# Stacking the keys by twelve SBUF-to-SBUF transfers per batch instead of a round trip through a DRAM buffer

## The chip, the cores and the metric

One Trainium2 chip; the kernel runs on 8 cores, each with its own query tokens of all eight batches. The metric is the device time of the slowest core in microseconds (us), as a median of several runs.

## The reference, cut to what matters

```python
h = layernorm(x) * (1 + ca) + sa            # x: 8 batches x 512 tokens x 128 channels
c_kv = h @ W_dkv.T
q = h @ W_dq.T @ W_uq.T                     # 16 heads of 8
attn = softmax(causal(q k_eff c_kv / sqrt(8)))
x = x + ga * (attn c_kv v_eff)
h = layernorm(x) * (1 + cb) + sb
for xt in batches:                          # a gated recurrence over the batch axis
    f, i, g = sigmoid(xt wf + c uf + bf), sigmoid(xt wi + c ui + bi), tanh(xt wc + c uc + bc)
    c = f * c + i * g
x = x + gb * tanh(h wo + c uo + bo)
```

## The kernel before

The work is a pipeline over eight batches, run in slots s = -4 to 7. In slot s TensorE makes keys, values and queries of batch s+4, the row scores of batch s+2 (from which VectorE takes the maxima), the scores of batch s that ScalarE exponentiates, and the weighting of batch s-1. The keys of a batch are split in a high part (ScalarE, Kn[..., 0]) and a low part (VectorE, Kn[..., 1]), each 128 partitions x 512; both matmuls of scores want them stacked in Kst as 96 rows (high, low, high) for each of four groups of 32 rows. In slot s the sync engine's queue loads batch s+7, brings the keys of batch s+3 from a DRAM buffer into Kst (keys_in), brings the maxima of batch s+1 (maxima_in), and sends the keys of batch s+4 to the DRAM buffer (keys_out), in that order. There are four buffers Kst and two buffers Kn; a Kst is free again once all five groups of scores of the batch four before it are made (b_ready), a Kn once its transfer out has landed (k_out).

Of the kernel before, what the change touches and what calls it, by code (L numbers as in the profile page):

```python
# [16 lines left out]
B, T, C = 8, 512, 128  # L17
# [5 lines left out]
NG = NH // HG  # L23
ROWS = HG * HS
PARTS = 3
# [13 lines left out]
KBUF, VBUF = 4, 6  # L39
# [25 lines left out]
LOADS = (("W_uk", "in_c"), ("wmod", "wmod"), ("causal_a", "causal_b"), ("wfT", "bias"))  # L65


def build(nc, xk, xo, w64, w128, scratch, out):
    f32, bf16, f32r = mybir.dt.float32, mybir.dt.bfloat16, mybir.dt.float32r
    ALU, ACT = mybir.AluOpType, mybir.ActivationFunctionType  # L70

    with ExitStack() as ctx:
        def sb(name, shape, dt=f32):
            return ctx.enter_context(nc.sbuf_tensor(name, shape, dt))
# [35 lines left out]
        Kn = sb("Kn", [128, 2, 2, T], f32r)  # L110
# [39 lines left out]
            g_made g_act uv_done s_done z_made h_act h_gated out_ready out_done""".split()  # L150
        S = {k: ctx.enter_context(nc.semaphore(k)) for k in names}
        x_in = [ctx.enter_context(nc.semaphore(f"x_in{b}")) for b in range(B)]
        k_out = [ctx.enter_context(nc.semaphore(f"k_out{i}")) for i in range(2)]
        k_in = [ctx.enter_context(nc.semaphore(f"k_in{i}")) for i in range(KBUF)]
        m_in = [ctx.enter_context(nc.semaphore(f"m_in{i}")) for i in range(2)]

# [11 lines left out]
        def has(b):  # L168
            return 0 <= b < B

        def k_ready(e, b):
            e.wait_ge(k_in[b % KBUF], 16 * PARTS * (b // KBUF + 1))

        def tokens(g):

# [36 lines left out]
        @block.sync  # L212
        def _(sp):
            sp.dma_start(X[:, 0], xk[0]).then_inc(x_in[0], 16)
            sp.dma_start(W64[:, :], w64).then_inc(S["w64_in"], 16)
            for b in range(1, 3):
                sp.dma_start(X[:, b], xk[b]).then_inc(x_in[b], 16)

            def keys_out(b):

                sp.wait_ge(S["k_low"], b + 1)
                if b >= 2:
                    k_ready(sp, b - 2)
                sp.dma_start(scratch[b % 2].rearrange("p r t -> r p t"), Kn[:, b % 2].bitcast(f32))\
                    .then_inc(k_out[b % 2], 16)

            def keys_in(b):

                sp.wait_ge(k_out[b % 2], 16 * (b // 2 + 1))
                if b >= KBUF:  # L230
                    sp.wait_ge(S["b_ready"], B_ITEMS * (b - KBUF + 1))
                dst = Kst[b % KBUF]
                for part, source in enumerate((0, 1, 0)):
                    sp.dma_start(dst[part * ROWS:(part + 1) * ROWS].bitcast(f32),
                                 scratch[b % 2, source].rearrange("(g r) t -> r g t", g=NG))\
                      .then_inc(k_in[b % KBUF], 16)

            def maxima_in(b):

                sp.wait_ge(S["nm_copied"], b + 1)  # L240
                if b >= KBUF:
                    sp.wait_ge(S["b_ready"], B_ITEMS * (b - KBUF + 1))
                dst = Qst[b % KBUF][STACK:STACK + MAX_ROWS].bitcast(f32)
                sp.dma_start(dst.rearrange("p g c -> p (g c)"), nmT[:, b % 2]).then_inc(m_in[b % 2], 16)

            for s in SLOTS:
                if has(s + 7) and s + 7 >= 3:
                    sp.dma_start(X[:, s + 7], xk[s + 7]).then_inc(x_in[s + 7], 16)
                if s == -3:
                    sp.dma_start(XO[:, :, :], xo).then_inc(S["xo_in"], 16)  # L250
                if has(s + 3):
                    keys_in(s + 3)
                if has(s + 1):
                    maxima_in(s + 1)
                if has(s + 4):
                    keys_out(s + 4)
            for n in range(0, PAIRS, 2):
                sp.wait_ge(S["out_ready"], n // 2 + 1)
                sp.dma_start(out[:, n:n + 2], XO[:, n:n + 2]).then_inc(S["out_done"], 16)
            sp.wait_ge(S["out_done"], 16 * (PAIRS // 2))  # L260
# [62 lines left out]
        def _(act):  # L323
# [24 lines left out]
            def high_keys(b):  # L348

                act.wait_ge(S["k_made"], b + 1)  # L350
                if b >= 2:
                    act.wait_ge(k_out[b % 2], 16 * (b // 2))
                act.activation(Kn[:, b % 2, 0], psM[:, 1], ACT.Copy).then_inc(S["k_high"], 1)

            def high_queries(b):
# [56 lines left out]
            for s in SLOTS[:-1]:  # L412
# [9 lines left out]
                if has(s + 4):  # L422
                    high_keys(s + 4)
# [329 lines left out]
        def _(pe):  # L753
# [41 lines left out]
            def row_scores(b, i):  # L795
                g, half = divmod(i, 2)
                if i == 0:
                    k_ready(pe, b)
                    pe.wait_ge(S["q_stacked"], b + 1)
                if A_ITEMS * b + i - 1 > 0:  # L800
                    pe.wait_ge(S["a_reduced"], A_ITEMS * b + i - 1)
                mm(psA[:, i % 2, 0:256 * (half + 1)], Qst[b % KBUF][0:STACK, g, half * HALF:(half + 1) * HALF],
                   Kst[b % KBUF][0:STACK, g, 0:256 * (half + 1)]).then_inc(S["a_ready"], 1)
# [71 lines left out]
            def gate_biases(g):  # L875

                _, n = GROUPS[g]
                if g < 3:
                    pe.wait_ge(S["h2_done"], g + 1)
                else:  # L880
                    pe.wait_ge(S["exp_done"], B_ITEMS * B)
                pe.wait_ge(S["bias_done"], 7)
                gates = gate_bank(g)[:, 0:3 * n * TQ].rearrange("p (i g q) -> p i g q", i=n, g=3)
                shares = share[:, 0:n * TQ].rearrange("p (i q) -> p i q", i=n)
                for j in range(3):
                    mm(gates[:, :, j], bias_parts[:, j * C:(j + 1) * C], shares, j == 0, False)
# [262 lines left out]
```

## Time and profile before

| | |
|---|---|
| median of 3 runs | 147.05 us (146.68 to 149.44) |
| the profiled execution's own time | 145.92 us |
| its span, slowest core | 143.7 us (cores: 141.2 to 143.7) |
| busy: PE, DVE, ACT, POOL | 84%, 63%, 39%, 33% |
| chain that ended last: PE, DVE, DMA | 58%, 25%, 5% |
| DMA packets, bytes | 8032, 15.03 MB |
| HBM read, written | 10.30 MB, 4.46 MB |

PE is TensorE, PEld its weight load, DVE VectorE, ACT ScalarE, POOL GpSimd, SPq the sync engine's DMA queue. Busy shares are means over the whole span; the chain is followed back from the last instruction to what released each step. L755 is the line of the matmul helper, so groups are told apart by their tiles.

### The profile page before, as it was taken

How to read it: one execution, taken by the hardware profiler on the slowest of the kernel's cores; microseconds unless marked ns; L12 is line 12 of the kernel's file. 1: busy time of each engine (PE TensorE's matmuls, PEld its weight loads, DVE VectorE, ACT ScalarE, POOL GpSimd, SP SyncE). 2: the span in 40 equal slices, each digit the busy share in tenths (PEclk: the TensorE clock that was granted, in tenths of full speed). 3: DMA queues.
4: the chain of work that ended last, by engine and by line, in shares of the span. 5: the costliest groups of instructions: out<-in, count | busy, mean ns of one | idle time of the engine just before them, and what ended most of it. 6: DMA issues, size and time to landing. Idle time of an engine off the chain costs nothing.

```text
span 143.7 us, 3271 instructions; the slowest of 8 cores (141.2 to 143.7 us)
## 1 busy us (share of the span) xinstructions
PE 120.6 (84%) x1210; PEld 95.1 (66%) x1210; DVE 89.8 (63%) x360; ACT 56.1 (39%) x120; POOL 47.8 (33%) x45
## 2 busy tenths in 40 slices
PE   7589896799697998989989965899996999995880
PEld 2156593777465685876876962798884889684750
DVE  6647439329797989959968759635876014665023
ACT  2101235153241665464465551235445465421111
POOL 8491643945829176364372005000001000111000
PEclk9999999779999999999999998579999999999555
DMA  3993058846796764538138308000000000000002
GB/s 101 215 318 116 2 178 222 281 137 140 218 213 188 175 193 153 115 146 193 33 146 215 143 14 219 3 5 0 2 7 0 7 0 7 0 0 0 5 0 73
DMA packets 8032, 15.03 MB, mean 105 GB/s; under 512 B 784, under 2 KB 1488, under 8 KB 8016
## 3 DMA queue, kind: packets, MB, share of 16 engines
q1 hardware_dynamic: 7440, 13.27, 32.5%
q10 hardware_dynamic: 576, 1.55, 4.3%
q8 instruction: 10, 0.16, 0.5%
q14 instruction: 6, 0.05, 0.1%
HBM read 10.30 MB, written 4.46 MB: 103 GB/s over the span
## 4 chain that ended last, share of the span: by engine, by line
PE 58%; DVE 25%; issue 5%; ACT 5%; DMA 5%; SPq 0%; DVEq 0%
PE psM L755 17%; PE psB L755 12%; PE psY L755 9%; PE psA L755 7%; DVE psA L503 7%; DMA W<-w 5%; PE psG L755 3%; PE psG L903 3%; DVE nmp L512 2%; DVE Qn L494 2%; PE psB L903 2%; DVE xn L612 2%; ACT Qn L360 2%; DVE bm L503 1%; PE psM L765 1%
## 5 line engine op out<-in xcount | busy, mean ns | idle before, releaser
L503 DVE CUSTOM_DVE_ANT_0 psA<-psA,causal_a 128x256 f32<-128x256 f32 x64 | 35.5, 569 | 12.8 <-PE psA L755 12.5
L378 ACT ACTIVATE P<-psB 128x512 f32<-128x512 f32 x40 | 23.8, 597 | 23.1 <-PE psB L755 22.9
L755 PE MATMUL psA<-Kst,Qst 96*128 96x256 f32 x64 | 25.4, 427 | 6.8 <-DVE bm L503 6.6
L755 PE MATMUL psB<-Qst,Kst 98*128 98x256 f32 (+3 forms) x128 | 24.2, 303 | 0.0
L755 PEld LDWEIGHTS psB<-Qst,Kst 98*128 98x128 f32 x128 | 18.5, 197 | 2.4 <-issue 1.2
L755 PEld LDWEIGHTS psA<-Kst,Qst 96*128 96x128 f32 x64 | 12.4, 197 | 10.4 <-DVE bm L503 9.7
L300 POOL TENSOR_TENSOR rstd<-varp,expo 128x1 f32<-128x1 f32 (+1 forms) x5 | 2.7, 544 | 49.6 <-DVE varp L555 49.6
L270 POOL TENSOR_TENSOR rstd<-varp,expo 128x4 f32<-128x4 f32 x8 | 8.1, 1012 | 27.3 <-DVE varp L484 27.3
L292 POOL TENSOR_TENSOR Qst<-Qn,W 96x1024 fp32r<-96x1024 f32 x8 | 15.1, 1890 | 4.4 <-PE psB L755 2.3
L755 PE MATMUL psY<-share 96*128 96x256 bf16 (+1 forms) x38 | 11.7, 383 | 1.0 <-POOL share L265 1.0
L755 PE MATMUL psY<-P,Va 128*32 128x32 f32 (+3 forms) x512 | 12.4, 248 | 0.0
L755 PE MATMUL psM<-share 96*128 96x192 bf16 (+1 forms) x48 | 12.1, 262 | 0.0
L755 PEld LDWEIGHTS psY<-P,Va 128*32 128x32 f32 x512 | 10.5, 117 | 1.7 <-issue 0.8
L755 PE MATMUL psB<-causal_b,ident_b 128*128 128x128 bf16 (+2 forms) x48 | 10.7, 250 | 0.0
L338 ACT ACTIVATE hT<-psM,modc 128x512 f32<-128x512 f32 x8 | 6.2, 777 | 11.5 <-PE psM L765 11.5
L755 PE MATMUL psM<-hT,WK 128*128 128x512 f32 x16 | 9.7, 693 | 1.1 <-ACT hT L338 1.1
L570 DVE SCALAR_TENSOR_TENSOR uu<-G,state 128x64 f32<-128x64 f32 x8 | 1.8, 224 | 14.2 <-ACT G L409 14.2
L755 PE MATMUL psM<-hT,WQ 128*96 128x64 f32 x64 | 9.4, 305 | 1.4 <-DVE Kn L488 1.4
L755 PEld LDWEIGHTS psM<-WV,hT 128*128 128x128 f32 x64 | 9.3, 209 | 1.8 <-issue 1.5
L494 DVE TENSOR_TENSOR Qn<-psM,Qn 32x256 fp32r<-32x256 f32 x8 | 3.4, 422 | 10.0 <-ACT Qn L360 10.0
L755 PEld LDWEIGHTS psM<-hT,WQ 128*96 128x96 f32 x64 | 8.1, 191 | 2.1 <-DVE Kn L488 2.1
L755 PE MATMUL psM<-WV,hT 128*128 128x128 f32 x64 | 9.3, 293 | 0.0
(125 smaller groups left out, 200.8 us busy)
## 6 DMA issues: line engine op xcount, KB each, us to landing
Kst<-scratch SPq DMA_DIRECT2D x24, 256.0 KB, 4.2
scratch<-Kn SPq DMA_DIRECT2D x8, 512.0 KB, 3.6
X<-xk SPq DMA_DIRECT2D x8, 256.0 KB, 4.5
W<-w ACTq DMA_DIRECT2D x1, 768.0 KB, 10.4
W<-w ACTq DMA_DIRECT2D x1, 384.0 KB, 6.1
XO<-xo SPq DMA_DIRECT2D x1, 256.0 KB, 4.7
out<-XO SPq DMA_DIRECT2D x2, 128.0 KB, 1.8
W<-w ACTq DMA_DIRECT2D x1, 199.0 KB, 4.7
```

The costliest lines, as they stand in the source:

```text
L270: pool.tensor_tensor(rstd[:, b % 2], varp[:, b % 2], expo[:, :], ALU.pow).then_inc(S["rstd1"], 1)
L292: pool.tensor_tensor(Qst[b % KBUF][0:STACK].rearrange("p g (j h q) -> p (g j) h q", j=NT, h=HG), q.unsqueeze(2).to_broadcast([STACK, n, HG ...
L300: pool.tensor_tensor(rstd2[p], varp2[p], expo[p, 0:1], ALU.pow).then_inc(S["rstd2_done"], 1)
L338: act.activation(hT[:, b % 2], psM[:, 0], ACT.Identity, bias=modc[:, 0, b:b + 1], scale=modc[:, 1, b:b + 1]).then_inc(S["h_done"], 1)
L360: act.activation(Qn[:, b % 2], psM[0:STACK, 1, 0:NG * TQ], ACT.Copy).then_inc(S["q_high"], 1)
L378: act.activation(P[b % 2][:, i], psB[:, (B_ITEMS * b + i) % 2], ACT.Exp, scale=SCALE)\
L494: dve.tensor_tensor(Qn[r, b % 2], psM[r, 1, 0:NG * TQ], Qn[r, b % 2].bitcast(f32), ALU.subtract)\
L503: dve.tensor_tensor_reduce(o, o, causal_a[:, 512 - n:512], 1.0, LOWEST, ALU.add, ALU.max, bm[:, b % 2, i:i + 1]).then_inc(S["a_reduced"], 1)
L512: dve.tensor_scalar(nmp[:, j, 0:A_ITEMS], bm[:, j], -1.0, None, ALU.mult).then_inc(S["nm_done"], 1)
L612: last = dve.tensor_scalar(xn[:, 0, t], X[:, 0, t], mv[:, 0, t, 0:1], rstd[:, 0, t:t + 1], ALU.subtract, ALU.mult)
L755: return pe.matmul(o, l, r, start=start, stop=stop)
L903: last = pe.matmul(gates_of(b)[:, j], w(name), state[:, :], start=False, stop=stop and j == 2, skip_group_check=second)
```

## The change

The DRAM buffer, keys_out and keys_in go. A new stack_keys(b), issued last in slot s = b-4, waits until Kst is free, then for the high keys, issues eight transfers of 32 rows x 2 KB from Kn into Kst, waits for the low keys and issues four more. Each counts 16 on k_in, so k_ready now waits for twelve transfers. ScalarE, ahead of overwriting a Kn, waits for the stacking of the batch two before it, in place of its transfer to DRAM. Nothing else of the work differs.

```diff
@@ build
-        k_out = [ctx.enter_context(nc.semaphore(f"k_out{i}")) for i in range(2)]
@@ k_ready(e, b)
-            e.wait_ge(k_in[b % KBUF], 16 * PARTS * (b // KBUF + 1))
+            e.wait_ge(k_in[b % KBUF], 16 * PARTS * NG * (b // KBUF + 1))
@@ sync engine
-            def keys_out(b):
-                sp.wait_ge(S["k_low"], b + 1)
-                if b >= 2:
-                    k_ready(sp, b - 2)
-                sp.dma_start(scratch[b % 2].rearrange("p r t -> r p t"), Kn[:, b % 2].bitcast(f32))\
-                    .then_inc(k_out[b % 2], 16)
-
-            def keys_in(b):
-                sp.wait_ge(k_out[b % 2], 16 * (b // 2 + 1))
-                if b >= KBUF:
-                    sp.wait_ge(S["b_ready"], B_ITEMS * (b - KBUF + 1))
-                dst = Kst[b % KBUF]
-                for part, source in enumerate((0, 1, 0)):
-                    sp.dma_start(dst[part * ROWS:(part + 1) * ROWS].bitcast(f32),
-                                 scratch[b % 2, source].rearrange("(g r) t -> r g t", g=NG))\
-                      .then_inc(k_in[b % KBUF], 16)
+            def stack_keys(b):
+                if b >= KBUF:
+                    sp.wait_ge(S["b_ready"], B_ITEMS * (b - KBUF + 1))
+                dst = Kst[b % KBUF]
+                for source, parts, done in ((0, (0, 2), "k_high"), (1, (1,), "k_low")):
+                    sp.wait_ge(S[done], b + 1)
+                    for g in range(NG):
+                        for part in parts:
+                            sp.dma_start(dst[part * ROWS:(part + 1) * ROWS, g].bitcast(f32),
+                                         Kn[g * ROWS:(g + 1) * ROWS, b % 2, source].bitcast(f32))\
+                              .then_inc(k_in[b % KBUF], 16)
@@ sync engine, in slot s
-                if has(s + 3):
-                    keys_in(s + 3)
                 if has(s + 1):
                     maxima_in(s + 1)
                 if has(s + 4):
-                    keys_out(s + 4)
+                    stack_keys(s + 4)
@@ ScalarE, high_keys(b)
                 act.wait_ge(S["k_made"], b + 1)
                 if b >= 2:
-                    act.wait_ge(k_out[b % 2], 16 * (b // 2))
+                    k_ready(act, b - 2)
                 act.activation(Kn[:, b % 2, 0], psM[:, 1], ACT.Copy).then_inc(S["k_high"], 1)
```

## Rows read from the trace of the kernel before

**Rows 1.** Waits of TensorE, whole span: engine, tile, releaser: us in total, times, longest

```profile
PE psA L755 <- DVE bm L503: 6.6, 9, 1.2
...
PE psA L755 <- DMA W<-w: 1.7, 1, 1.7
```

**Rows 2.** The page's DMA issues: out<-in, count, KB each, median us to landing

```profile
Kst<-scratch SPq DMA_DIRECT2D x24, 256.0 KB, 4.2
scratch<-Kn SPq DMA_DIRECT2D x8, 512.0 KB, 3.6
```

**Rows 3.** Timeline around slots 0 to 2: start us, us, what [idle before <-releaser]

```profile
53.93 0.34 PE L755 MATMUL psB<-causal_b,ident_b 128*128 128x128 bf16 x2
...
55.40 1.27 SPq L234 DMA_DIRECT2D Kst<-scratch  x3
...
57.40 0.63 SPq L244 DMA_DIRECT2D Qst<-nmT  x1
...
65.40 0.49 PE L755 MATMUL psB<-Qst,Kst 98*128 98x256 f32 x2
```

More of the change, by code:

```diff
@@ L65, with build @@
 LOADS = (("W_uk", "in_c"), ("wmod", "wmod"), ("causal_a", "causal_b"), ("wfT", "bias"))
-def build(nc, xk, xo, w64, w128, scratch, out):
+def build(nc, xk, xo, w64, w128, out):
     f32, bf16, f32r = mybir.dt.float32, mybir.dt.bfloat16, mybir.dt.float32r
@@ L1140 @@
            for k, v in in_maps[0].items()]
-    scratch = nc.dram_tensor("scratch", [2, 2, 128, T], f32, kind="Internal").ap()
     out = nc.dram_tensor("out", [128, PAIRS, C], f32, kind="ExternalOutput").ap()
-    build(nc, *aps, scratch, out)
+    build(nc, *aps, out)
     r = run_bass_kernel_spmd(nc, in_maps, core_ids=list(range(CORES)))
```

## The prediction

> Where the change acts the kernel is bound by TensorE and VectorE handing the score banks to each other, not by the keys. TensorE's longest wait is for VectorE's row maxima, 6.6 us over nine times; the only DMA it waits for is the first weights, 1.7 us, and none for Kst [rows 1]. So the round trip that goes, 3.6 us out and 4.2 us back [rows 2], lies off the path, and removing it gives about 0.
>
> What the change adds is work for the sync queue and a new order in it. Three stacking transfers take 1.27 us to issue, 0.42 each [rows 3]; twelve take about 5.1 us. From batch 4 on they start only when the scores of the slot are all made. For batch 4 that is 53.93 + 0.34 = 54.3 us [rows 3], so the last is issued near 59.4. The maxima of batch 2, issued at 57.40 before, now queue behind them: 59.4, plus 0.63 to issue, plus a landing that I estimate at 2 to 3.6 us (the median of the larger transfer out, [rows 2]), gives 62 to 63.6. They are wanted by the scores that begin at 65.40 [rows 3], so 2 to 3 us are left. The stacked keys, landed by about 63, are wanted right after 65.40 as well. In the first slots there is no such wait, and the queue is idle for most of each slot. ScalarE's new wait for the stacking two batches back is met half a slot early. The bytes moved fall from 1280 to 768 KB a batch, but no path waits for them.
>
> The sum is 147.05 + 0 = 147.0 us. The strongest way to slower: if one 32-row transfer costs 0.8 us or more to issue in place of 0.42, twelve take 9.6 us, the maxima land near 67, and three slots lose about 1.5 us each: 151.5 us. A gain would need the lighter DMA traffic to shorten a wait that no row shows.
>
> I predict 147.0 us, range 145.6 to 149.3. Chances: faster by over 2% 0.07, within 2% 0.77, slower by over 2% 0.16.

## The result and the profile after

The change made the kernel slightly slower.

| | before | after |
|---|---|---|
| median of 20 runs | 146.53 us | 147.55 us |
| ratio to before, 95% interval | | 1.0078 (1.0054 to 1.0102) |
| profiled execution: time, span of the slowest core | 145.92, 143.7 us | 147.41, 145.6 us |
| spans of the eight cores | 141.2 to 143.7 us | 142.5 to 145.6 us |
| core spans over 145.0 us, in the runs compared | 1 of 144 | 21 of 128 |

(The count for before is from the runs beside the experiments.) The ratio and the counts of spans leave out the executions in which one die ran over 1% longer at a lower clock, or that took over 1.5% more than the fastest; the medians do not.

The lines of the page after that stand for the traffic, and its DMA issues (columns as in [rows 2]):

```profile
DMA packets 7009, 10.85 MB, mean 75 GB/s; under 512 B 1808, under 2 KB 2512, under 8 KB 6992
...
HBM read 4.00 MB, written 0.26 MB: 29 GB/s over the span
...
Kst<-Kn SPq DMA_DIRECT2D x96, 64.0 KB, 2.0
```

The DRAM traffic went as intended (before: 10.30 MB read, 4.46 written), and a stacking transfer lands 2.0 us after its issue, against 3.6 out and 4.2 back in [rows 2]. None of that shows in the time. TensorE's waits on core 5, the slowest core after (columns as in [rows 1]):

```profile
PE psA L746 <- DVE bm L494: 6.2, 8, 1.2
PE psA L746 <- DMA W<-w: 3.7, 1, 3.7
...
PE psB L746 <- issue: 1.5, 1, 1.5
```

The third line has no counterpart before: the scores of batch 0 stood still once for 1.5 us. "issue" says that no releaser is on record; the only thing that this matmul waits for and that came late is the transfer of the maxima, whose landing the trace does not hold. The sync queue of the same core, from the first stacking on:

```profile
18.29 7.40 SPq L227 DMA_DIRECT2D Kst<-Kn  x12
25.73 0.57 SPq L241 DMA_DIRECT2D X<-xk  x1
26.34 0.46 SPq L243 DMA_DIRECT2D XO<-xo  x1
26.85 9.08 SPq L227 DMA_DIRECT2D Kst<-Kn  x12
35.97 0.57 SPq L241 DMA_DIRECT2D X<-xk  x1
36.58 7.30 SPq L227 DMA_DIRECT2D Kst<-Kn  x12
43.93 0.57 SPq L241 DMA_DIRECT2D X<-xk  x1
44.54 0.76 SPq L237 DMA_DIRECT2D Qst<-nmT  x1
45.35 8.29 SPq L227 DMA_DIRECT2D Kst<-Kn  x12
```

The queue issues without a pause (0.05 us or less from the end of one to the start of the next). Twelve stackings take 7.40 us, 0.62 each, where [rows 3] had 0.42; three batches of them and the loads between fill 18.29 to 44.54. The 9.08 us of the second batch hold one issue that was far longer than the others:

```profile
27.40 2.34 SPq L227 DMA_DIRECT2D Kst<-Kn  x1
```

On each of the other seven cores one issue of that batch took 1.3 to 1.7 us; why is not known. Only after all this are the maxima of batch 0 issued. On the same core before, timeline:

```profile
37.74 0.27 ACT L386 ACTIVATE nmT<-psM 16x128 f32<-16x128 f32 x1 [0.45 <-PE psM L812]
37.74 1.26 SPq L234 DMA_DIRECT2D Kst<-scratch  x3
39.05 0.81 SPq L244 DMA_DIRECT2D Qst<-nmT  x1
...
44.24 0.49 PE L755 MATMUL psB<-Qst,Kst 98*128 98x256 f32 x2
44.87 0.17 DVE L512 TENSOR_SCALAR nmp<-bm 128x8 fp32r<-128x8 f32 x1
...
53.88 0.17 DVE L512 TENSOR_SCALAR nmp<-bm 128x8 fp32r<-128x8 f32 x1
```

and after:

```profile
45.80 0.17 DVE L503 TENSOR_SCALAR nmp<-bm 128x8 fp32r<-128x8 f32 x1
...
46.94 0.77 PE L746 MATMUL psB<-Qst,Kst 98*128 98x256 f32 x2 [1.53 <-issue]
...
58.16 0.17 DVE L503 TENSOR_SCALAR nmp<-bm 128x8 fp32r<-128x8 f32 x1
```

VectorE's negation of the maxima (nmp<-bm) comes once a slot and marks its length. Before, core 5 had them at 44.87 and 53.88: slot 0 took 9.01 us. After it takes 58.16 - 45.80 = 12.36 us. Of the 3.35 us more, 1.53 are the wait; the rest falls in with a lower clock (the first two matmuls of scores took 0.77 us in place of 0.49). Windows of core 5 after (busy us and instructions of PE, PEld, DVE, ACT, POOL; granted clock; DMA share; GB/s):

```profile
40.00:43.00 3.00, 3.00 (x25) 2.57 (x23) 2.50 (x12) 1.35 (x4) 2.23 (x3) 1.00 0.43 108
43.00:46.00 3.00, 1.36 (x9) 0.82 (x7) 2.54 (x8) 0.68 (x2) 2.68 (x2) 0.99 0.42 126
46.00:47.00 1.00, 0.06 (x1) 0.09 (x1) 1.00 (x9) 0.23 (x1) 0.00 (x0) 0.50 0.51 158
47.00:49.00 2.00, 2.00 (x7) 1.56 (x8) 0.96 (x4) 0.76 (x2) 0.00 (x0) 0.50 0.39 100
49.00:51.00 2.00, 2.00 (x6) 0.94 (x5) 1.66 (x11) 0.11 (x1) 0.19 (x1) 0.50 0.49 119
...
53.00:55.00 2.00, 2.00 (x20) 2.00 (x19) 1.07 (x4) 1.24 (x3) 1.01 (x1) 1.00 0.43 107
```

The granted clock is 1.00 (2.4 GHz) until the idle time and 0.50 (1.2 GHz) from 46 us to past 51, though TensorE is busy all through from 47 on. Ahead of the fall it was busy for 1.36 of 3 us. Core 6 of the same execution, whose maxima are issued at 43.50 and whose scores begin at 46.65 without a wait, keeps the full clock, busy for 1.96 of the same 3 us:

```profile
43.00:46.00 3.00, 1.96 (x15) 1.55 (x14) 2.32 (x8) 0.84 (x3) 2.86 (x4) 1.00 0.58 145
46.00:49.00 3.00, 2.96 (x14) 1.91 (x15) 2.74 (x17) 1.49 (x3) 1.16 (x1) 1.00 0.44 108
49.00:51.00 2.00, 2.00 (x18) 1.86 (x16) 1.93 (x13) 1.57 (x3) 0.00 (x0) 1.00 0.41 100
```

Two cores of eight met the long wait in this execution: 5 (slot 0: 12.36 us) and 0 (wait of 1.86 us, slot 0: 44.80 to 57.41, 12.61 us). The other six took 9.0 us. They had little to spare: their maxima were issued 2.8 to 3.7 us ahead of the scores, where the kernel before had 5.1 to 6.3, and on the two cores that waited the scores began 2.4 and 2.8 us after the issue. The metric is the slowest core, so a few unlucky cores an execution set it. Hardly anything else was lost: slot 0 began at 44.8 to 47.8 us (before: 44.9 to 47.3), and from there to the end of the span the six took 96.3 to 96.5 us (before, all eight: 96.3 to 96.8), the two 100.1 and 99.8. The two were also the first to begin slot 0, at 44.80 and 45.80 us against 45.97 to 47.77 on the others, so only a part of their loss shows in the slowest span.

### The profile page after: what moved, and what is told of

It is laid out like the page before. It is cut to its first block, busy times and chain, and to the rows that moved or that the text cites. A ratio compares the mean times of both kernels' runs of the same rounds, so it can differ in the third digit from the quotient of the medians.

```text
span 145.6 us, 3329 instructions; the slowest of 8 cores (142.5 to 145.6 us)
## 1 busy us (share of the span) xinstructions
PE 120.3 (83%) x1210; PEld 94.3 (65%) x1210; DVE 89.8 (62%) x360; ACT 56.4 (39%) x120; POOL 47.6 (33%) x45
## 3 DMA queue, kind: packets, MB, share of 16 engines
q1 hardware_dynamic: 6416, 9.08, 23.9%
## 4 chain that ended last, share of the span: by engine, by line
PE 62%; DVE 20%; issue 6%; DMA 5%; ACT 5%; SPq 0%; DVEq 0%
PE psM L746 19%; PE psB L746 14%; PE psY L746 9%; PE psA L746 8%; DMA W<-w 5%; DVE psA L494 5%; PE psG L746 3%; PE psG L894 3%; PE psM L756 2%; DVE Qn L485 2%; ACT Qn L351 2%; PE psB L894 2%; DVE nmp L503 2%; DVE bm L494 1%; ACT h2T L392 1%
## 5 line engine op out<-in xcount | busy, mean ns | idle before, releaser
L369 ACT ACTIVATE P<-psB 128x512 f32<-128x512 f32 x40 | 23.8, 598 | 25.3 <-PE psB L746 25.1
L746 PE MATMUL psA<-Kst,Qst 96*128 96x256 f32 x64 | 26.1, 440 | 6.4 <-DVE bm L494 6.2
L746 PE MATMUL psB<-Qst,Kst 98*128 98x256 f32 (+3 forms) x128 | 25.4, 313 | 1.5 <-issue 1.5
L746 PEld LDWEIGHTS psB<-Qst,Kst 98*128 98x128 f32 x128 | 19.3, 205 | 4.7 <-issue 3.5
L746 PE MATMUL psY<-P,Va 128*32 128x32 f32 (+3 forms) x512 | 12.4, 248 | 0.0
L746 PE MATMUL psM<-hT,WK 128*128 128x512 f32 x16 | 10.6, 747 | 1.1 <-ACT hT L329 1.1
L746 PEld LDWEIGHTS psM<-hT,WQ 128*96 128x96 f32 x64 | 7.6, 178 | 2.4 <-DVE Kn L479 2.4
```

The costliest lines, as they stand in the source:

```text
L369: act.activation(P[b % 2][:, i], psB[:, (B_ITEMS * b + i) % 2], ACT.Exp, scale=SCALE)\
L746: return pe.matmul(o, l, r, start=start, stop=stop)
```

## The experiments

Two theories. Queue: issuing twelve transfers a batch fills the sync queue in the first slots, the maxima of batch 0 come late, TensorE waits and its clock falls. Traffic: transfers from SBUF to SBUF themselves disturb the engines, or the keys come late.

### e1_maxima_on_act: the changed kernel, maxima issued by ScalarE's queue

```diff
@@ ScalarE, copy_maxima(b)
                 act.activation(nmT[:, b % 2], ...).then_inc(S["nm_copied"], 1)
+                act.wait_ge(S["nm_copied"], b + 1)
+                if b >= KBUF:
+                    act.wait_ge(S["b_ready"], B_ITEMS * (b - KBUF + 1))
+                act.dma_start(dst.rearrange("p g c -> p (g c)"), nmT[:, b % 2]).then_inc(m_in[b % 2], 16)
@@ sync engine, in slot s
-                if has(s + 1):
-                    maxima_in(s + 1)
```

> The changed kernel with one thing different: ScalarE's queue issues the transfer of the row maxima right after ScalarE has copied them, so it no longer stands behind the twelve stacking transfers of the sync queue. Queue theory (twelve issues of about 0.61 us fill the sync queue in the first slots, so the maxima of batch 0 are issued near 43 to 44.5 us, after the scores of batch 0 want them on some cores; TensorE waits up to 1.5 us and its clock falls): the maxima are issued within 0.5 us of their copy, no core's slot 0 is longer than about 9.1 us between VectorE's negations, and the ratio to the kernel before is 1.000, between 0.997 and 1.003. Traffic theory (transfers from SBUF to SBUF slow the engines' own access, or keys come late): the ratio stays at 1.006 to 1.010.

Measured: 146.31 us against 146.20 of before, ratio 0.998 (0.994 to 1.001). Core 4, timeline:

```profile
37.59 0.27 ACT L367 ACTIVATE nmT<-psM 16x128 f32<-16x128 f32 x1 [0.45 <-PE psM L798]
37.89 1.24 ACTq L372 DMA_DIRECT2D Qst<-nmT  x1
...
44.20 0.30 PEld L741 LDWEIGHTS psB<-Qst,Kst 98*128 98x128 f32 x2
44.23 0.48 PE L741 MATMUL psB<-Qst,Kst 98*128 98x256 f32 x2
```

No wait stands before the scores; slot 0 takes 9.0 us on all eight cores, and none of 64 core spans is over 145.0 us. The sync queue issues the same 96 transfers as in the changed kernel, with the same gapless start. The whole loss is gone with the place of the 8 KB transfer of maxima, one a batch; the maxima of batch 0 are now issued 6.3 us or more ahead of the scores on every core. That is what the queue theory said; the traffic theory falls.

### e3_loads_early: the changed kernel, four loads issued before the first stacking

```diff
@@ sync engine, in slot s
-                if has(s + 7) and s + 7 >= 3:
+                if has(s + 7) and s + 7 in (3, 7):
                     sp.dma_start(X[:, s + 7], xk[s + 7]).then_inc(x_in[s + 7], 16)
-                if s == -3:
+                if s == -4:
+                    sp.wait_ge(S["w_rest"], 16)
+                    for b in range(4, 7):
+                        sp.dma_start(X[:, b], xk[b]).then_inc(x_in[b], 16)
                     sp.dma_start(XO[:, :, :], xo).then_inc(S["xo_in"], 16)
```

> The changed kernel with three loads of X and the load of XO (about 2.2 us of issuing) taken out of the first slots: the sync queue issues them ahead of the first stacking, once the weights have landed, while it would idle. All else is kept, the twelve transfers and their order before the maxima. Queue theory: the maxima of batch 0 are issued about 2.2 us earlier, near 41 to 42.3 us, and land before the scores want them near 45; ratio to the kernel before 1.000 to 1.004. Traffic theory: the stacking transfers are all there, so 1.006 to 1.010.

Measured: 145.89 us against 146.20, ratio 0.998 (0.996 to 1.000). The sync queue of core 4, the slowest:

```profile
12.32 1.28 SPq L245 DMA_DIRECT2D X<-xk  x3
13.65 0.43 SPq L246 DMA_DIRECT2D XO<-xo  x1
18.25 23.79 SPq L227 DMA_DIRECT2D Kst<-Kn  x36
42.09 0.76 SPq L237 DMA_DIRECT2D Qst<-nmT  x1
```

From the first stacking to the maxima it is 23.84 us in place of 26.25 (over all cores 23.0 to 25.1 in place of 25.3 to 26.3), and slot 0 takes 9.0 us on every core. Here order and number of the stackings are those of the changed kernel; freeing about 2.3 us of the queue in the first slots (three loads of X and the one of XO) was enough. The ratio lies a little under the expected 1.000 to 1.004. Queue theory again.

### e4_before_late_maxima: the kernel before, one transfer of maxima made late

```diff
@@ sync engine, in slot s
                 if has(s + 1):
+                    if s + 1 == 0:
+                        sp.wait_ge(S["nm_copied"], 1)
+                        for i in range(DUMMIES):          # 9
+                            sp.dma_start(dump[:, i], X[0:ROWS, 0].rearrange("p t c -> p (t c)"))\
+                              .then_inc(S["dumped"], 16)
                     maxima_in(s + 1)
```

> The kernel before, with nine transfers of 32 rows x 2 KB from SBUF into an unused buffer issued between the copy of the maxima of batch 0 and their transfer, and nowhere else. Queue theory: nine issues at about 0.6 us put that one transfer 5 to 5.6 us late, as in the changed kernel; on cores whose first slots run at the full clock slot 0 grows from 9.0 to some 11 to 12.5 us, and the ratio to the kernel before is 1.005 to 1.015. If one such issue costs 0.42 us the delay is 3.8 us and little or nothing is lost. Traffic theory: 0.6 MB of extra traffic at one point does nothing, 1.000 within 0.003.

Measured: 149.66 us, ratio 1.024 (1.021 to 1.028). Core 4, the slowest:

```profile
40.30 0.27 ACT L393 ACTIVATE nmT<-psM 16x128 f32<-16x128 f32 x1 [0.45 <-PE psM L819]
40.59 5.67 SPq L259 DMA_DIRECT2D dump<-X  x9
46.31 0.77 SPq L246 DMA_DIRECT2D Qst<-nmT  x1
...
48.42 0.77 PE L762 MATMUL psB<-Qst,Kst 98*128 98x256 f32 x2 [1.37 <-issue]
```

and its windows (columns as above):

```profile
46.00:49.00 3.00, 1.53 (x8) 1.15 (x9) 2.54 (x15) 0.78 (x1) 1.32 (x1) 0.77 0.50 160
49.00:52.00 3.00, 3.00 (x9) 1.69 (x8) 2.29 (x12) 0.86 (x2) 0.00 (x0) 0.50 0.66 169
```

The delay of one transfer brings back the picture of the changed kernel: wait, half clock, slot 0 of 12.3 to 12.6 us, here on seven of eight cores, and 28 of 32 core spans over 145.0 us. The loss was above my range of 0.5 to 1.5%. This delay runs from each core's own copy of the maxima (5.6 to 5.7 us on all) and so strikes nearly every core, while in the changed kernel it depends on how each core's first slots fall. Nine such issues cost 0.63 us each even with no stacking about. The nine copies are transfers from SBUF to SBUF too, so this run by itself does not part the two theories; the one with the maxima on ScalarE's queue does.

### e2_dram_in_twelve: the kernel before, with twelve transfers in

```diff
@@ k_ready(e, b)
-            e.wait_ge(k_in[b % KBUF], 16 * PARTS * (b // KBUF + 1))
+            e.wait_ge(k_in[b % KBUF], 16 * PARTS * NG * (b // KBUF + 1))
@@ sync engine, keys_in(b)
-                    sp.dma_start(dst[part * ROWS:(part + 1) * ROWS].bitcast(f32),
-                                 scratch[b % 2, source].rearrange("(g r) t -> r g t", g=NG))\
-                      .then_inc(k_in[b % KBUF], 16)
+                    for g in range(NG):
+                        sp.dma_start(dst[part * ROWS:(part + 1) * ROWS, g].bitcast(f32),
+                                     scratch[b % 2, source, g * ROWS:(g + 1) * ROWS])\
+                          .then_inc(k_in[b % KBUF], 16)
```

> The kernel before, with its DRAM round trip, but the three transfers into Kst split by group into twelve of 64 KB. Queue theory: the time follows the number of issues and not where the bytes come from; in the first slots out (0.4), its landing (3.7), twelve issues (7.4 if one costs 0.61 as in the changed kernel) and the loads (1.0) take about 12.5 us a slot against slots of 8.3 to 9, so the kernel is slower than the one before by 3 to 7%, and one issue of 32 rows from DRAM costs about 0.6 us. If the price of an issue goes with a source in SBUF, an issue costs 0.42 here and the loss is smaller, 1 to 3%. Traffic theory: no transfer is from SBUF to SBUF, so the time is that of the kernel before, 1.000 within 0.003.

Measured: 153.05 us, ratio 1.048 (1.045 to 1.052). Core 0, the slowest, its sync queue:

```profile
40.78 5.41 SPq L235 DMA_DIRECT2D Kst<-scratch  x12
46.24 0.81 SPq L245 DMA_DIRECT2D Qst<-nmT  x1
```

Twelve transfers of 64 KB from DRAM take 5.41 us, 0.45 each. So the price of an issue goes with the kind of transfer, as the second branch said; but the loss was 4.8% and not the 1 to 3% of that branch. Here the keys also wait for the way out to land (out issued at 36.95, first in at 40.78) and stand ahead of the maxima, and on cores 1, 5 and 6 TensorE waits for Kst itself, 3.0 to 3.5 us in two waits. With no transfer from SBUF to SBUF of keys at all the kernel is slower than the changed one, where the traffic theory wanted 1.000. As a measure of the issues' number alone this run is mixed.

## Why the prediction was wrong

Forecast was no change, 147.0 us within 145.6 to 149.3. The time, 147.55 us, lies in the range, but the kernel is slower by 0.8% (1.0078, 1.0054 to 1.0102), clear of noise. That 147.0 came near to 147.55 is in part luck: the forecast stood on 147.05 us, the median of three runs, and over twenty the kernel before took 146.53. The cause: in the first slots the sync queue, busy issuing stacking transfers without a gap, sends the row maxima of batch 0 too late on some cores; TensorE waits 1.5 to 1.9 us, its clock falls to half, and slot 0 takes 12.4 to 12.6 us in place of 9.0. With the maxima issued by ScalarE's queue and all else as changed the ratio was 0.998 (0.994 to 1.001), with about 2.3 us of loads moved out of the busy stretch 0.998 (0.996 to 1.000), and the kernel before, with only that one transfer made late by nine copies that nobody reads, took 1.024 (1.021 to 1.028).

- **The round trip through DRAM lies off the path: right.** With the maxima out of the way the kernel with SBUF-to-SBUF stacking ran at 0.998 of before, an interval that holds 1. Taking away 3.6 us out and 4.2 us back gained nothing that could be measured, and reading 4.00 in place of 10.30 MB from HBM neither.
- **Twelve issues cost about 5.1 us, at 0.42 each: mis-sized.** They cost 7.3 to 7.6 us, 0.62 each, and 8.1 to 9.1 in the second batch, where one issue took 1.3 to 2.3 us. The 0.42 was read from transfers out of DRAM; sent out of DRAM in twelve pieces of the same 64 KB the keys took 5.41 us, 0.45 each. The price was taken from another kind of transfer.
- **"In the first slots the queue is idle for most of each slot": the step that failed.** It was said without a sum. A slot there is about 8 to 9 us; twelve stackings (7.4 and more) and the loads (0.6 to 1.0) fill it. On the slowest core the queue ran without idle time from 18.29 us until the maxima of batch 0 went out at 44.54, five and a half microseconds later than the 39.05 of the same core before, though ScalarE had copied them by 38.93. At 0.45 an issue the three stackings would have taken 6.0 us less (3 x (7.40 - 5.41), an estimate from two of the traces), and the maxima would have left before the scores wanted them. The one long issue on that core, 2.34 us, is 1.7 us of the delay; it was not tried apart.
- **The maxima behind the stackings were the right suspect, at the wrong batch.** The prediction followed the maxima of batch 2, which have the wait for a free Kst ahead of them, and found 2 to 3 us to spare. They did go late (on core 1 at 61.66 us, where 59.4 was forecast and 57.40 stood before) but the scores, from 64.65, did not wait. Batch 0 is tighter: no stage yet works for older batches, so the slots are short, and three stackings follow each other.
- **The strongest way to slower named this chain but priced it wrong.** It asked for 0.8 us an issue and gave 151.5 us. It took 0.62, struck once and not in three slots, and on a few cores: 21 of 128 core spans were over 145.0 us, against 1 of 144 before, none of 64 with the maxima on ScalarE's queue and none of 72 with the loads moved. In the profiled execution the two cores that lost 3.4 and 3.6 us were those that began slot 0 first, so that the slowest core was 145.6 us where the slowest of the other six was 144.1. Over all executions about 1 us remains.
- **A wait was counted at its own length.** The way to slower took 1.5 us for each slot that waits. On core 5 the wait was 1.53 us and slot 0 grew by 3.35: the granted clock was 1.00 until TensorE fell idle, after 3 us in which it had been busy for 1.36, and 0.50 from 46 to past 51 us. By the Trainium skill, "TensorE: Matmul & The Clock Gate", section "What's actually happening", the slow clock is the default state and activity lifts it; the trace agrees: the clock was back at 1.00 by 53 us, with TensorE busy from 47 on, and on core 6, which had no wait and was busy for 1.96 of the same 3 us, it stayed at 1.00. On core 1 a wait of 0.45 us for the maxima of batch 1 left the clock at 1.00, and slot 1 took 9.99 us in place of 9.80.
- The Trainium skill, "DMA: Bandwidth & Descriptors", section "Issuing engines are not separate DMA queues", says that issuing from several engines saves only the time to initiate a transfer, "which is usually small relative to the DMA itself". Here the measurements bear out what is saved, but not that it is small: one issue took 0.62 us where the transfer landed 2.0 us after its start, and since the issues follow each other while the transfers overlap, the twelve of a batch came to 7.4 us. Moving one 8 KB transfer a batch to another queue gave the whole loss back.

What stays open: the changed kernel was not run again beside the experiments, so its own ratio on their chip is not known; that the loss can be had there is shown by the run with one transfer made late, and that it lies in slot 0 alone by the trace of the changed kernel. The median core span of the changed kernel was 143.8 us, and that of the kernel before, in the runs beside the experiments, 142.9. Short waits such as that of core 1 may be part of it, and a difference between two sets of runs another; no run parts them. The kernel with the maxima on ScalarE's queue and the one with the early loads had 142.9 and 142.8. Why one issue of the second batch took 1.3 to 2.3 us is open too.

## What to carry to other kernels

A queue that issues transfers is a resource with a sum of its own: add up its issues for the shortest slot, not for the steady one, and look what small transfer stands behind the new ones. Read the price of an issue from a transfer of the same kind (here SBUF to SBUF), for it did not follow the bytes. Compare also how long before its use each small transfer is issued, on every core: here 5.1 to 6.3 us had shrunk to 0.9 to 3.7. If TensorE can run dry for even 1.5 us, count the clock it loses besides (here 3.35 us in all), and remember that the slowest of eight cores is what is timed.

## What the runs showed of the hardware that was not expected

- The price of an issue on the sync queue went with the kind of transfer and hardly with its size: 0.38 to 0.39 us for 512 KB from SBUF to DRAM, 0.42 for 256 KB from DRAM (three in 1.27), 0.45 for 64 KB from DRAM (twelve in 5.41), 0.62 for 64 KB from SBUF to SBUF (twelve in 7.40, and nine copies in 5.67), 0.63 to 0.81 for the 8 KB of the maxima.
- One issue of the second batch of stackings took 1.3 to 1.7 us on seven cores and 2.34 on the eighth, the other eleven 0.5 to 0.6. The kernel with the loads moved had one of 1.2 to 1.9 us there too.
- The loads of X, unchanged, cost 0.57 us each between the stackings, 0.47 in the kernel before and 0.43 when three went out together before the first stacking. Why was not tried.
- A late transfer of 8 KB moved the kernel by 2.4%. Taking the bytes to and from HBM from 14.8 to 4.3 MB moved it by nothing that could be measured (0.998, 0.994 to 1.001, with the maxima on ScalarE's queue).
